# Attention groups of a wide and a narrow tile, the product two groups behind, and weight magnitudes on VectorE and GpSimd

**Profiler page.** The page is one execution under the profiler, slowest core; times in us unless marked ns, Lnnn a source line. Parts: engine busy times, 40 slices in busy tenths (PEclk is TensorE's granted clock), DMA queues, the critical chain, the costliest instruction groups (busy, mean ns, idle before and its releaser), DMA issues. The chain is left out here.

```text
span 3499.9 us, 43307 instructions; the slowest of 8 cores (3482.6 to 3499.9 us)
## 1 busy us (share of the span) xinstructions
PE 2655.9 (76%) x12930; PEld 1180.6 (34%) x12930; DVE 1831.1 (52%) x2870; ACT 1177.3 (34%) x2190; POOL 680.5 (19%) x672
## 2 busy tenths in 40 slices
PE   2666666666556666656664299999999999999998
PEld 1233322333222222222222144444444444444443
DVE  3355455554544566555665255555555555555553
ACT  1366565566523444444444111111111111111110
POOL 1101111111003666666666200000000000000000
PEclk9977778777578778777775599999999999999999
DMA  8477787766864767777777812222122222222221
GB/s 235 107 172 166 164 175 174 166 151 161 214 147 91 166 163 179 163 168 166 171 170 165 248 43 58 58 61 61 47 56 61 61 61 55 57 58 61 61 52 42
DMA packets 910179, 422.99 MB, mean 121 GB/s; under 512 B 818176, under 2 KB 873600, under 8 KB 904832
## 3 DMA queue, kind: packets, MB, share of 16 engines
q1 hardware_dynamic: 909952, 420.23, 51.2%
HBM read 187.32 MB, written 39.85 MB: 65 GB/s over the span
## 5 line engine op out<-in xcount | busy, mean ns | idle before, releaser
L827 ACT ACTIVATE P<-S,nm 128x1024 bf16<-128x1024 f32 (+7 forms) x768 | 660.7, 866 | 590.3 <-DVE nm L772 340.5
L767 DVE TENSOR_REDUCE nmt<-S 128x1 f32<-128x1024 f32 (+7 forms) x512 | 487.6, 984 | 129.2 <-PE S L677 97.7
L677 PE MATMUL S<-KT,QT 128*128 128x512 bf16 (+3 forms) x1280 | 403.4, 416 | 194.9 <-ACT P L827 135.7
L1046 PE MATMUL psG<-w8g,xqT 128*128 128x512 fp8e4 x2048 | 464.7, 380 | 48.2 <-DMA xqT<-xq 36.0
L1046 PE MATMUL psU<-w8u,xqT 128*128 128x512 fp8e4 x2048 | 462.8, 379 | 13.3 <-DVE gup L1147 13.3
L1064 PE MATMUL psD<-w8d,gqT 128*128 128x512 fp8e4 x2048 | 448.7, 380 | 11.7 <-DMA gqT<-gupq 11.7
L1087 ACT ACTIVATE gates<-psG,fg 128x1024 f32<-128x1024 f32 x128 | 142.9, 1116 | 929.2 <-PE psG L1046 928.8
L695 PE MATMUL S<-PT,V 128*64 128x256 bf16 (+1 forms) x2304 | 191.4, 326 | 251.1 <-ACT P L827 177.4
L1147 DVE TENSOR_TENSOR gup<-psU,gates 128x1024 f32<-128x1024 f32 x128 | 156.6, 1223 | 429.8 <-PE psU L1046 429.8
L193 PE MATMUL S<-hT,wqb 128*128 128x512 bf16 x1024 | 357.8, 513 | 5.5 <-DVE QT L209 5.5
L900 POOL TENSOR_SCALAR wr<-wr 128x1024 f32<-128x1024 f32 x96 | 351.7, 3663 | 15.4 <-POOL wr L896 13.0
(11 more groups left out here) (85 smaller groups left out, 2203.5 us busy)
## 6 DMA issues: line engine op xcount, KB each, us to landing
xb<-x SPq DMA_DIRECT2D x32, 512.0 KB, 5.6
wq<-wqp SPq DMA_DIRECT2D x16, 1024.0 KB, 6.1
wst<-wgT SPq DMA_DIRECT2D x16, 1024.0 KB, 6.2
wst<-wuT SPq DMA_DIRECT2D x16, 1024.0 KB, 6.6
wst<-wdT SPq DMA_DIRECT2D x16, 1024.0 KB, 6.1
wr<-wgT SPq DMA_DIRECT2D x32, 512.0 KB, 4.9
wr<-wuT SPq DMA_DIRECT2D x32, 512.0 KB, 5.5
wr<-wdT SPq DMA_DIRECT2D x32, 512.0 KB, 5.2
```

Source lines behind the costliest of these rows:

```text
L677: mm = tensor.matmul(out=S[:, o + b:o + b + ww], lhsT=q[:, 128 * u.i:128 * u.i + 128], rhs=kt[:, col + b:col + b + ww], start=True, stop=n ...
L767: vown.count(vector.tensor_reduce(out=nmt[:, h + x:h + x + 1], in_=S[:, o:o + w], axis=AX.X, op=ALU.max, negate=True))
L827: scalar.activation(out=Pb[n4][:, c0:c0 + w], in_=S[:, 1024 * slot:1024 * slot + w], func=AF.Exp, bias=nm[:, U % 8:U % 8 + 1], accum_out=d ...
L1046: mm = tensor.matmul(out=ps[:, 512 * n:512 * (n + 1)], lhsT=xqT[t % 2][:, 128 * k: 128 * k + 128], rhs=wsb[:, a:a + 512], start=(k == 0), ...
```

**Starting point.**

- median of 3 runs: 3507.07 us (3506.07 to 3559.95)
- profiled execution, time: 3501.48 us
- its span, slowest core: 3499.9 us
- spans of the 8 cores: 3482.6 to 3499.9 us
- PE (TensorE) busy: 2655.9 us, 76%
- DVE (VectorE) busy: 1831.1 us, 52%
- ACT (ScalarE) busy: 1177.3 us, 34%
- POOL (GpSimd) busy: 680.5 us, 19%
- DMA: 422.99 MB, mean 121 GB/s

**Reference program.**

```python
h = lnorm(x)                                       # (16, 2048, 1024), 2 sequences per core
q = concat(h @ Wq, rope(h @ Wqr))                  # 64 + 32 wide per head
latent = h @ Wkvd
k = concat(latent @ Wku, rope(h @ Wkr))            # the rope part is shared by the heads
v = latent @ Wvu
scores = where(causal, q @ k.T / sqrt(96), -inf)
e = exp(scores - max(scores))
attn = e / (sum(e) + exp(lobo_log))
x = x + (attn @ v) @ Wo
scale = 1 / clip(mean(abs(w)), 1e-5)               # for w_gate, w_up, w_down
wq = clip(round(w * scale), -1, 1) / scale
x = x + bitlinear(silu(bitlinear(lnorm(x), w_gate)) * bitlinear(lnorm(x), w_up), w_down)
```

**Modification.** A group now holds tiles 15-g and g of both heads, the wide one (`r` = 1) and the narrow one in turn: wide and narrow of head 0, then wide and narrow of head 1. The product, with the transposed reciprocals ahead of it, comes two groups behind, after the second unit; the next pair's projections move behind the fourth unit. `PT` holds the wide tile's blocks from column 1024 on and the narrow tile's from column 0, and the product's matmuls cover both tiles up to block g and the wide one alone beyond. The weights come in 96 pieces of 1024 columns in both stages, one and two per group in turn, loaded a group ahead. In attention 0 VectorE clears the sign bit of a piece and GpSimd adds it to a running sum, where ScalarE had done both in one pass over 2048 columns. In attention 1 GpSimd rounds the pieces ahead of making `hi` and `lo`.

```diff
                 u = Unit()
                 u.P = NPAIR * sq + Gl // 8
                 u.n = 4 * (Gl % 8) + n4
-                u.i, u.hd = u.n // 2, u.n % 2
+                u.hd, u.r = n4 // 2, 1 - n4 % 2
+                u.i = 15 - Gl % 8 if u.r else Gl % 8
                 u.ki = 128 * (u.i + 1)
...
+            if n4 == 1 and Gl >= 2:
+                g = NG * sq + Gl - 2
+                pv_slot[g] = (ring, hold[ring])
+                hold[ring] = (("at", g + 1),)
+                ring = (ring + 1) % 4
+            if n4 == 3 and Gl < NG - 8:
                 m = 8 * (NPAIR * sq + Gl // 8 + 1) + Gl % 8
                 kq_slot[m] = (ring, hold[ring])
                 hold[ring] = (("q", m + 1), ("k", m + 1))
...
+    def pieces_of(Gl):
+        a = 3 * (Gl // 2) + Gl % 2
+        return range(a, a + 1 + Gl % 2) if 0 <= Gl < NG else range(0)
...
             def _(sync):
...
+                            o = 1024 * u.r
                             sync.dma_start_transpose(
-                                out=PT4[Gl % 2][u.hd][:, r, 0:u.i + 1, :],
+                                out=PT[Gl % 2][u.hd][:, o:o + u.ki].rearrange(
+                                    "p (j q) -> p j q", q=128),
                                 in_=Pb[n4][:, 0:u.ki]).then_inc(p_T[n4], 16)
...
+                        if n4 == 2:
+                            load_weights(Gl + 1)
...
                 def pv(Gl, o):
                     p, g = divmod(Gl, 8)
-                    J = 2 * g + 2
-                    for j in range(J):
-                        r0 = 1 if j == J - 1 else 0
+                    for j in range(16 - g):
                         for hd in range(2):
                             a = E * j + 64 * (2 * p + hd)
+                            pt = PT[Gl % 2][hd]
+                            if j <= g:
+                                mm = tensor.matmul(
+                                    out=S[64 * hd:64 * hd + 64,
+                                          o:o + 256].rearrange(
+                                              "p (r q) -> p r q", q=128),
+                                    lhsT=V[:, a:a + 64],
+                                    rhs=pt[:, 0:2048].rearrange(
+                                        "p (r j q) -> p r j q", r=2,
+                                        q=128)[:, :, j, :],
+                                    start=(j == 0), stop=False)
+                            else:
+                                mm = tensor.matmul(
+                                    out=S[64 * hd:64 * hd + 64,
+                                          o + 128:o + 256],
+                                    lhsT=V[:, a:a + 64],
+                                    rhs=pt[:, 1024 + 128 * j:
+                                           1152 + 128 * j],
+                                    start=False, stop=(j == 15 - g))
...
+                        if n4 == 1 and Gl >= 2:
+                            slot, waits = pv_slot[Gg - 2]
+                            hold_for(waits)
+                            tensor.wait_ge(d_hl, Gg - 1)
+                            reciprocals(Gl - 2, 1024 * slot + 512)
+                            for b in range(4):
+                                tensor.wait_ge(p_T[b], 16 * (Gg - 1))
+                            pv(Gl - 2, 1024 * slot)
+                        if n4 == 3 and Gl < NG - 8:
                             P = NPAIR * s + Gl // 8 + 1
...
-                        if n4 == 3 and Gl >= 1:
-                            slot, waits = pv_slot[Gg - 1]
-                            for b in range(4):
-                                tensor.wait_ge(p_T[b], 16 * Gg)
-                            hold_for(waits)
-                            pv(Gl - 1, 1024 * slot)
-                            tensor.wait_ge(d_hl, Gg)
-                            reciprocals(Gl - 1, 1024 * slot + 512)
...
+                def magnitude(c):
+                    w = wr[c % 4][:].bitcast(U32)
+                    vector.wait_ge(w_in[c % 4], 16 * (c // 4 + 1))
+                    vector.tensor_scalar(
+                        out=w, in0=w, scalar1=0x7fffffff, scalar2=None,
+                        op0=ALU.bitwise_and).then_inc(w_pos, 1)
...
-                        if n4 == 0 and Gl >= 2:
+                        if n4 == 1 and Gl >= 2:
                             b = Gl % 2
                             o = 1024 * pv_slot[Gg - 2][0]
                             vector.wait_ge(r_sb, Gg - 1)
+                            vector.wait_ge(pv_ps, Gg - 1)
...
+                        if n4 % 2 == 1:
+                            x = n4 // 2
+                            if s == 0:
+                                for c in pieces_of(Gl)[x:x + 1]:
+                                    magnitude(c)
+                            else:
+                                for c in pieces_of(Gl - 1)[x:x + 1]:
+                                    ternary(c)
...
-                            scalar.activation(
-                                out=wst[stat % 2][:], in_=wst[stat % 2][:],
-                                func=AF.Abs,
-                                accum_out=accb[:, stat:stat + 1]).then_inc(
-                                    w_abs, 1)
...
+                def sum_of_magnitudes(c):
...
+                    gpsimd.wait_ge(w_abs, c)
+                    gpsimd.tensor_tensor(acc[:], acc[:], w[:],
+                                         ALU.add).then_inc(w_abs, 1)
+
+                def rounded(c):
+                    wi = c // 32
+                    w = wr[c % 4]
+                    gpsimd.wait_ge(t_in[c % 4], 16 * (c // 4 + 1))
+                    gown.count(gpsimd.tensor_scalar(
+                        out=w[:], in0=w[:], scalar1=sw[:, wi:wi + 1],
+                        scalar2=MAGIC, op0=ALU.mult, op1=ALU.add))
+                    gown.settle(gpsimd)
+                    gpsimd.tensor_scalar(
+                        out=w[:], in0=w[:], scalar1=MAGIC, scalar2=1.0,
+                        op0=ALU.subtract, op1=ALU.min).then_inc(t_c, 1)
...
+                    if s == 0:
+                        for c in pieces_of(Gl - 1):
+                            sum_of_magnitudes(c)
+                    else:
+                        for c in pieces_of(Gl):
+                            rounded(c)
+                    if Gl >= 1:
                         gpsimd.wait_ge(d_rec, Gg)
```

More of the change, by code:

```diff
@@ L13 @@
 FP8 = mybir.dt.float8e4
+U32 = mybir.dt.uint32
 AF = mybir.ActivationFunctionType
@@ L389, in _ @@
                 if s == 1:
[L390 to L394, removed]
                     vector.wait_ge(w_sum, 1)
@@ L516, in build_program @@
     npiece = 0
-    for Gg in range(SEQ * NG + SEQ):
-        sq, Gl = divmod(Gg, NG + 1)
+    for Gg in range(SEQ * (NG + 2)):
+        sq, Gl = divmod(Gg, NG + 2)
         if Gl == 0:
@@ L559, in weight_piece @@
     def weight_piece(c):
[L561 to L568, removed]
+        wi, a = divmod(c, 32)
+        w = d[("wgT", "wuT", "wdT")[wi]]
+        k, off = divmod(1024 * a, w.shape[1])
+        return w.rearrange("(k p) n -> p k n", p=128)[:, k, off:off + 1024]
+    def pieces_of(Gl):
+        a = 3 * (Gl // 2) + Gl % 2
+        return range(a, a + 1 + Gl % 2) if 0 <= Gl < NG else range(0)
     def stage_attention(s):
         sc = ExitStack()
-        Pb = [sb("P%d_%d" % (s, b), [128, T], BF16, sc) for b in range(4)]
-        PT = [[sb("PT%d_%d%d" % (s, b, h), [128, NST * 256], BF16, sc)
+        Pb = [sb("P%d_%d" % (s, b), [128, 1024 if b % 2 else T], BF16, sc)
+              for b in range(4)]
+        PT = [[sb("PT%d_%d%d" % (s, b, h), [128, 24 * 128], BF16, sc)
                for h in range(2)] for b in range(2)]
-        PT4 = [[PT[b][h][:].rearrange("p (r j q) -> p r j q", r=2, q=128)
-                for h in range(2)] for b in range(2)]
         nm = sb("nm%d" % s, [128, 8], F32, sc)
         nmt = sb("nmt%d" % s, [128, 4], F32, sc)
-        den = [sb("den%d_%d" % (s, b), [128, 8], F32, sc) for b in range(2)]
+        den = [sb("den%d_%d" % (s, b), [128, 6], F32, sc) for b in range(2)]
         dsum = [sb("dsum%d_%d" % (s, b), [128, 4], F32, sc) for b in range(2)]
@@ L585, in stage_attention @@
         atb = [sb("atb%d_%d" % (s, b), [128, 256], BF16, sc) for b in range(2)]
+        wr = [sb("wr%d_%d" % (s, b), [128, 1024], F32, sc) for b in range(4)]
         if s == 0:
-            wst = [sb("wst%d" % b, [128, 2048], F32, sc) for b in range(2)]
+            acc = sb("wacc", [128, 1024], F32, sc)
         else:
-            wr = [sb("wr%d" % b, [128, 1024], F32, sc) for b in range(4)]
             w8 = [sb("w8o%d" % b, [128, 1024], FP8, sc) for b in range(3)]
@@ L597, in _, with load_weights @@
             def _(sync):
-                stat = 0
-                tl = ts = 0
+                def load_weights(Gl):
+                    for c in pieces_of(Gl):
+                        if s == 0:
+                            need(sync, w_abs, c - 3)
+                        else:
```

(151 more changed lines are left out.)

54 lines of the change are left out of this document (15 added, 39 removed).

**Predicted.** No engine was taken as full; evened DMA transposes set a floor of 9.8 and 9.9 us per group. Savings of 64 x 1.5 + 64 x 2.2 = 237 us gave 3270 us, range 3170 to 3430.

**Outcome.** Run time went up by 0.68%.

The kernel after the change takes 3531.35 us (median of 4 runs, 3529.65 to 3536.33), that of before 3507.07 us: a ratio of 1.0068, with a 95% interval of 1.0048 to 1.0088. It is a little slower, where 237 us less were forecast. In some executions the cores of one die or of both run slower whatever the kernel; every ratio and run time here leaves those out (of the kernel before one run of 3559.95 us, with which its median is 3509.52 us), and the one profile in which a die was slowed (VectorE's passes half a group later) is read on a core of the other die.

What follows compares the result with a forecast made beforehand.

Steps and rivals of the forecast that it cites:

- Even groups bring the time near the DMA queues' floor: Attention stages: pairing tile 15-g with g evens the transposes; 10.8 and 11.4 us per group, from 12.3 and 13.6.
- Little of VectorE's new passes on the path: Attention 0: 96 added VectorE passes over 1024 elements, little of it on the path; VectorE busy 53 to 60%.
- Taking 48 passes off ScalarE: Attention 0: removes 48 ScalarE passes of 1.9 us, in line with the exponentials that release score slots.
- The 72 us for which TensorE waited for `lo` go: Attention 1: TensorE's 72.3 us wait for GpSimd's `lo` is removed, because the product comes two groups behind.
- The way to the other side that the prediction named: Both attention stages: VectorE's added waits stall the maxima, 0.7 us more per group, about 3600 us; chance of slower 0.09.
- Its reading that the rounding fills 0.64 of attention 1: Attention 1: GpSimd's rounding, one of the waits in VectorE's fixed order, was said to fill 0.64 of the stage already.

**Why the prediction was wrong.**

The change made the kernel slower by 0.7% (0.5 to 0.9%), where 237 us less were forecast. The main cause is that two engines with a fixed order of work, VectorE in attention 0 and GpSimd in attention 1, came to stand for weight loads and long weight passes ahead of work on which the scores, exponentials and products depend. In attention 0 VectorE stood 161 us for loads; with its passes merely put half a group later it stood 10.5 us, and the stage fell from 806 to 686 us. In attention 1 TensorE stood 223 us for GpSimd's `lo` (the low part of the reciprocals that it transposes); with the rounding half a group later too, that was 9.6 us, and the stage fell from 837 to 698 us. With both shifts, and nothing else, the kernel takes 3273 us.

**Even groups bring the time near the DMA queues' floor: borne out once the two waits are gone, with the floor a little too low.** The prediction took a floor of 9.8 and 9.9 us per group from the mean DMA shares before. With the magnitudes back on ScalarE, attention 0 ran at a share of 0.98 and 669 us, 10.4 us of DMA time per group (0.98 x 669 / 63). With both shifts the stages take 11.1 us per group each, against 10.8 and 11.4 us forecast. So the gain that was forecast exists: 232 us in the two stages (775.0 - 702.4 + 857.2 - 697.5), close to the 237 us forecast, for a kernel with those two waits gone. That the sum agrees so well is partly luck: it came as 73 and 160 us, where 96 and 141 us were forecast.

**Little of VectorE's new passes on the path, since it was busy 53 to 60%: this step failed.** A busy share says how much work an engine has, not where it stands still. The pass itself is 0.7 to 0.8 us, but it waits for a load, and the next maximum stands behind it: ScalarE's wait for the maxima of wide tiles in attention 0 went from 140 to 352 us. The prediction put the wait for these loads at nothing. They come "a group ahead", but they were issued behind the third unit's exponential, its transpose and a store, and wanted behind the second unit of the next group: in one place of the timeline the pass started 4.9 us after its load was issued, and VectorE stood 3.1 us of that.

**Taking 48 passes off ScalarE, in line with the exponentials, as a relief: not borne out.** With the magnitudes back on ScalarE, 95 us of work, and the rest of the change kept, attention 0 took 669 us; on VectorE and GpSimd at the better place it took 686 us. So the move off ScalarE was itself a small loss (684 against 663 us over cores 4 to 7).

**The 72 us for which TensorE waited for `lo` go, since the product is two groups behind: this failed too.** The slack of one group was spent at once, since the change also put one or two roundings, of 4.7 us each (1.12 + 3.62), with their own wait for loads, ahead of `lo`. The wait grew to 223 us; ScalarE stood 284 us for the reciprocals transposed behind it and VectorE 283 us for the product. Putting the second rounding alone behind `lo` brought 44 us; only with both moved half a group later, so that the loads had longer to land, did the wait go, and GpSimd's own wait for loads with it (195 to 47 us).

**The way to the other side that the prediction named** was close to this mechanism: waits in VectorE's fixed order (product, reciprocals, GpSimd's rounding) that stall the maxima. It did not name the weight loads, nor TensorE's wait for GpSimd. It put 0.7 us more per group on it; measured were 0.5 us more in attention 0 (31.2 / 63) and 0.3 us less in attention 1. Its reading that the rounding fills 0.64 of attention 1 is GpSimd's whole work in 220 us; the rounding alone took 465 of 857 us, 0.54. A time that is not faster by over 2% had a chance of 0.22 in all; it should have had more, since the diff shows both new waits ahead of critical work.

**A second cost that no term held:** GpSimd's adding of pieces slowed the minimum over single columns with which VectorE ends the maximum of a wide tile, from 0.16 to 0.78 us in the mean of 125. With the adding narrowed to 32 columns it took 0.21 us and attention 0 fell by 34 us (24 us in the mean of the cores), though VectorE still stood 174 us for loads. It is well behind the first cost: with the loads' wait gone and minima still at 0.52 us the stage fell by 120 us.

Left open: whether balanced groups or the product two groups behind brings more of the gain (they were not tried apart); the magnitudes on ScalarE together with the late rounding, which was not run; and the 13 us that the stretch between the stages grew by after the change (with both shifts it is back at 148 us).

**What to carry to other kernels.**

Before work is moved to an engine that is "half idle", ask of each new instruction what it waits for and what stands behind it in that engine's order; a wait for a load in front of a link of the critical ring costs time whatever the busy share says (here 161 us of waits went to 10 us, and 120 us of the stage with them). Put such side work as late as its own deadline allows: half a group later, the same instructions on the same engines turned a loss of 0.7% into a gain of nearly 7%. And when a change frees a wait by one group of slack, look in the same diff for what spends that slack.

**What the runs showed of the hardware.**

A GpSimd addition over 1024 columns (2.35 us) held up VectorE's minimum of two single columns in SBUF: that took 0.16 us before, 0.78 us in the mean with the addition beside it and 2.30 us at most, nearly the addition's length. With the addition narrowed to 32 columns the mean was 0.21 us. The Trainium skill, "SBUF — State Buffer", section "SBUF: two separate sides", says that a VectorE operation with two SBUF inputs and a GpSimd operation that reads SBUF take a shared pair of ports from each other, and that the later one waits for the whole of the other. The trace agrees for the addition: the 50 minima that started beside one took 1.6 us in the mean and ended with it.

The trace does not agree for the second step of GpSimd's rounding (3.62 us). In attention 1 of the kernel after 36 minima started beside it. They took 0.22 us in the mean and 0.88 us at most, and each that was held up ended within 1.1 us of the step's start. Beside the first step (1.12 us) the three that started there ended with it, after 0.76 to 1.04 us. Why the second step lets go early was not tried.

The DMA time of a group is no fixed sum. This is the window of attention 1 before (columns as above):

```profile
1094.00:1951.00 857.00, 521.31 (x2820) 233.96 (x2820) 512.92 (x780) 394.02 (x873) 560.89 (x419) 0.73 0.75 169
```

Per group it was 10.2 us before (0.75 x 857 / 63) and 11.2 us with both shifts (1.01 x 698 / 63) for about the same bytes (169 GB/s x 857 us and 206 GB/s x 698 us, 145 and 144 MB), so a floor taken from queues that were not full came out low.
